# The first two sums of an output tail go from VectorE to GpSimd

### What does this kernel compute?

```python
x = x + xattn(layernorm(x), ctx_1024, Wq, bq, Wk, bk, Wv, bv)
# ffn(layernorm(x)), added to x:
gate_logits = jnp.einsum('bsd,de->bse', x, gate_w) + gate_b
weights, indices = jax.lax.top_k(gate_logits, 2)
weights = jax.nn.softmax(weights, axis=-1)
h = jnp.einsum('bsd,edh->ebsh', x, w1) + b1[:, None, None, :]
xh, gh = jnp.split(h, 2, axis=-1)
out_e = jnp.einsum('ebsf,efd->ebsd', silu(gh) * xh, w2) + b2[:, None, None, :]
sel = jnp.take_along_axis(jnp.transpose(out_e, (1, 2, 0, 3)), indices[..., None], axis=2)
ffn = jnp.sum(sel * weights[..., None], axis=2)
```

### What does the change do?

GpSimd makes the sums of the first two parts. VectorE makes all products, and the sums of the last two parts. Each product on VectorE now counts up `first_ready`, which GpSimd waits for; the sums of the last two parts count up a semaphore of their own, and SyncE waits for the one or the other.

```diff
+ON_GPSIMD = 2
...
             for c, (first, end) in enumerate(BACK):
-                sp.wait_ge(res_ready, c + 1)
+                sp.wait_ge(res_ready if c < ON_GPSIMD else res_ready_v, c % ON_GPSIMD + 1)
                 sp.dma_start(out_t[:, first:end, :], res[:, first:end, :]).then_inc(out_done, 16)
...
             for c, (first, end) in enumerate(BACK):
                 v.wait_ge(y_in_s[c], 16)
                 for t in range(first, end):
-                    st.done(stt(res[:, t, :], y_in[:, t, 0, :], tok[:, 6, t:t + 1], x1_sb[:, t, :], ALU.mult, ALU.add))
-                st.settle()
-                v.wait_ge(second_ready, end)
-                tt(res[:, first:end, :], res[:, first:end, :], y_in[:, first:end, 1, :], ALU.add).then_inc(res_ready, 1)
+                    stt(res[:, t, :], y_in[:, t, 0, :], tok[:, 6, t:t + 1], x1_sb[:, t, :], ALU.mult, ALU.add).then_inc(first_ready, 1)
+                if c >= ON_GPSIMD:
+                    v.wait_ge(first_ready, end)
+                    v.wait_ge(second_ready, end)
+                    tt(res[:, first:end, :], res[:, first:end, :], y_in[:, first:end, 1, :], ALU.add).then_inc(res_ready_v, 1)
...
+            for first, end in BACK[0:ON_GPSIMD]:
+                p.wait_ge(first_ready, end)
+                p.wait_ge(second_ready, end)
+                tt(res[:, first:end, :], res[:, first:end, :], y_in[:, first:end, 1, :], ALU.add).then_inc(res_ready, 1)
```

More of the change, by code:

```diff
@@ L299, in build @@
         y_in_s = [sem(f"y_in{c}") for c in range(4)]
-        p_ready, second_ready, res_ready, out_done = (sem(n) for n in ("p_ready", "second_ready", "res_ready", "out_done"))
+        p_ready, first_ready, second_ready, res_ready, res_ready_v, out_done = (
+            sem(n) for n in ("p_ready", "first_ready", "second_ready", "res_ready", "res_ready_v", "out_done"))
         block = ctx.enter_context(nc.Block())
```

### What does the profiler show before the change?

The page is one execution under the profiler, slowest core; times in us unless marked ns, Lnnn a source line. Parts: engine busy times, 40 slices in busy tenths (PEclk is TensorE's granted clock), DMA queues, the critical chain, the costliest instruction groups (busy, mean ns, idle before and its releaser), DMA issues.

```text
span 266.6 us, 4816 instructions
## 1 busy us (share of the span) xinstructions
PE 206.1 (77%) x1454; PEld 189.2 (71%) x1454; DVE 155.8 (58%) x410; ACT 93.4 (35%) x230; POOL 130.8 (49%) x199
## 2 busy tenths in 40 slices
PE   8999988999990066699959996698799869969100
PEld 6898967998980054699849986598798759959100
DVE  4882898799968885344524644354475244435246
ACT  0562651111517594333323333233233123223043
POOL 0000453257730007567776676858588857684300
PEclk9965999999997559979986999989999777997855
DMA  7999300000015521101211121111111112122085
GB/s 215 299 334 323 94 2 0 0 2 0 2 25 210 163 92 38 43 20 44 44 46 32 30 41 38 49 31 40 41 41 39 47 34 39 39 39 41 20 319 154
DMA packets 14270, 20.74 MB, mean 78 GB/s; under 512 B 2672, under 2 KB 9360, under 8 KB 14224
## 3 DMA queue, kind: packets, MB, share of 16 engines
q1 hardware_dynamic: 9872, 14.06, 16.7%
q0 software_dynamic: 3008, 5.87, 9.4%
q10 hardware_dynamic: 1376, 0.64, 1.0%
HBM read 15.61 MB, written 4.95 MB: 77 GB/s over the span
## 4 chain that ended last, share of the span: by engine, by line
PE 42%; POOL 18%; issue 14%; DVE 13%; DMA 6%; another core or an unknown queue 3%; ACT 1%; DVEq 1%; POOLq 1%; SPq 0%
POOL y_rows L902 8%; POOL spec L884 7%; PE bank L1138 5%; PE bank L938 4%; PE bank L990 4%; PE bank L991 4%; PE bank L1128 4%; PE bank L953 3%; PE bank L975 2%; PE bank L1124 2%; PE bank L1125 2%; DMA spec<-xn_rows,lists_now 2%; DMA xq<-y_rows 2%; PE bank L1010 2%
## 5 line engine op out<-in xcount | busy, mean ns | idle before, releaser
L468 ACT ACTIVATE prod<-bank,b_col 128x256 f32<-128x256 f32 x84 | 38.0, 475 | 95.4 <-PE bank L1128 76.7
L1138 PE MATMUL bank<-w_sb,prod 128*128 128x128 f32 x336 | 49.3, 295 | 15.3 <-DVE prod L792 10.7
L1138 PEld LDWEIGHTS bank<-w_sb,prod 128*128 128x128 f32 x336 | 43.1, 202 | 20.4 <-DVE prod L792 14.5
L792 DVE SCALAR_TENSOR_TENSOR prod<-bank,b_col,prod 128x256 f32<-128x256 f32 x84 | 37.9, 481 | 32.5 <-ACT prod L468 18.6
L1124 PE MATMUL bank<-xT_hi,w_hi 128*128 128x256 f32 x168 | 53.3, 317 | 0.0
L1125 PE MATMUL bank<-xT_hi,w_lo 128*128 128x256 f32 x168 | 51.1, 304 | 0.0
L1128 PE MATMUL bank<-xT_lo,w_hi 128*128 128x256 f32 x168 | 51.0, 303 | 0.0
L902 POOL DMA_INDIRECT y_rows<-spec,lists_now x42 | 43.4, 1034 | 10.0 <-issue 8.2
L884 POOL DMA_INDIRECT spec<-xn_rows,lists_now x40 | 41.0, 1024 | 9.2 <-issue 8.7
L1124 PEld LDWEIGHTS bank<-xT_hi,w_hi 128*128 128x128 f32 x168 | 36.1, 215 | 0.2
L1125 PEld LDWEIGHTS bank<-xT_hi,w_lo 128*128 128x128 f32 x168 | 36.0, 214 | 0.0
(11 more groups left out here) (177 smaller groups left out, 340.1 us busy)
## 6 DMA issues: line engine op xcount, KB each, us to landing
xq<-in_L_ffn_w SPq DMA_DIRECT2D x2, 1024.0 KB, 5.1
xq<-y_rows SPq DMA_DIRECT2D x2, 640.0 KB, 5.2
xq<-in_x SPq DMA_DIRECT2D x2, 512.0 KB, 6.0
x_sb<-in_L_ffn_w SPq DMA_DIRECT2D x1, 1024.0 KB, 12.0
w_spare<-in_L_ffn_w SPq DMA_DIRECT2D x1, 1024.0 KB, 12.9
xn_rows<-xq SPq DMA_DIRECT2D x4, 256.0 KB, 2.3
xq<-y_rows SPq DMA_DIRECT2D x2, 384.0 KB, 4.8
const<-const_table SPq DMA_DIRECT2D x1, 675.0 KB, 10.4
```

The source lines that it names most:

```text
L468: nc.scalar.activation(silu[:, c, :], bank[:, c, XT:2 * XT], ACT.Silu, bias=b1_col[:, e * 2 * FC + FC + c:e * 2 * FC + FC + c + 1]).then_i ...
L792: stt(act[:, c, :], bank[:, c, 0:XT], b1_col[:, e * 2 * FC + c:e * 2 * FC + c + 1], silu[:, c, :], ALU.add, ALU.mult).then_inc(act_ready, 1)
L1138: last = mm(bank[:, 5 + h, 0:D], act[:, c, h * P:(h + 1) * P], w2_sb[:, e * FC + c, :], start=(c == 0), stop=(c == FC - 1))
```

### How long did it take before?

| | before |
|---|---|
| time, median of 3 runs | 266.62 us (266.18 to 272.98) |
| profiled execution, own time | 268.39 us |
| profiled execution, span of the trace | 266.6 us |
| VectorE busy | 155.8 us (58%) |
| ScalarE busy | 93.4 us (35%) |
| GpSimd busy | 130.8 us (49%) |
| last scatter lands to end of span | 253.0 to 266.6 us |

### What was predicted before the run?

The tail behind the loop was taken to bound the span, with VectorE the longer engine. Of 1.39 us of sums taken from VectorE, 0.63 would be gained, bringing 266.6 to near 266.0 us, range 265.3 to 267.0.

### Faster or slower?

The edit cost 1.4% of the run time.

| | before | after |
|---|---|---|
| time, median of 10 runs | 269.4 us (266.18 to 272.98) | 271.63 us (267.86 to 273.71) |
| ratio after to before | | 1.0139, 95% interval 1.0079 to 1.02 |
| profiled execution, own time | 268.39 us | 275.13 us |
| profiled execution, span | 266.6 us | 273.3 us |
| issue of the first load of the tail | 253.02 | 256.27 |

The kernel became slower by about 1.4%, some 3.7 us. The ratio leaves out runs disturbed by a second, slower state, which is why it isn't the quotient of the two medians. Three of the 6.7 us between the two spans stand ahead of the tail, where both kernels issue the same instructions: over the eight traces of this study the first load of the tail was issued anywhere from 249.7 to 257.0 us. So the tail is measured here from that load, in which TensorE has no part.

A forecast was written before the change was run, and what follows sets the result against it.

The forecast's parts named there:

- The last store keeps its 2.5 us: End of the tail: the last store still lands some 2.5 us after its issue, and SyncE's store order costs nothing.
- VectorE's third sum would start 0.63 us earlier: Tail on VectorE: third sum starts near 261.25 instead of 261.88, bound by ScalarE's tenth product; the rest of 1.39 us becomes waiting.
- Contention as the way to a slower time: GpSimd's sums against VectorE's products: twice as long for 1.75 us of overlap, third sum at 262.6, time about 267.4 us.
- GpSimd needs about 1.6 us for 640 columns: GpSimd's second sum: from 1.28 us for 512 columns, about 1.6 us for 640, running 259.65 to 261.25.
- Within 2%: Whole kernel time: chance 0.97 of a change within 2%, 0.01 of faster and 0.02 of slower by over 2%.

### Why was the prediction wrong?

The main cause of the slower time is GpSimd's DRAIN. A DRAIN is the instruction with which each engine closes the kernel's block; GpSimd's is over 7.7 to 7.8 us after the last instruction of GpSimd, and all engines wait for it. Before the change that last instruction was a scatter, ended 1.3 us ahead of the first load of the tail, and the DRAIN was over 7 us ahead of the other engines. The change put the second sum last, ended 9.0 us behind the first load: 10.4 us later, 7 of which were slack. The tail, from the issue of the first load of the results to the end of the span, grew from 13.6 to 17.0 us, 3.4 us, and the kernel by 1.4% (0.8% to 2.0%), about 3.7 us. The 17.0 add up with no held product of VectorE in them: 5.7 us until the second part's data are there, 1.7 for ScalarE's products of it, 1.6 for GpSimd's sum, 7.8 for the DRAIN, and 0.2. Left out alone, the DRAIN took the changed kernel's tail from 17.0 to 14.3 us; in the kernel before, a GpSimd sum of one cell in that place, with no sum moved, made it 17.5 and 17.6 us; the same with a DRAIN put ahead of it made it 13.5.

Point by point:

- **"The last store keeps its 2.5 us", and with it the span ends.** This step failed. The prediction gave a reduction of 0.63 us, to 266.0 us, because it took the last store for the end of the program and had no term for GpSimd's end. The store path did end some 2.3 us behind the last sum, but SyncE then waited another 2.5 us for GpSimd's DRAIN. Behind the last scatter the chain of waits of the kernel before didn't show that engine, as it was then off the path; the instructions booked to the block's end did, with 9.8 us for one DRAIN.
- **VectorE's third sum would start 0.63 us earlier.** This step failed too: counted from the first load the third sum started after 10.0 us, before the change after 8.9. Part of that was data: the second part landed 5.7 instead of 5.1 us after the first load. The rest was contention: one product of VectorE took 1.63 us instead of 0.35, held while GpSimd's second sum ran. With the DRAIN at the end left out, the data landed as before, and the third sum started 1.27 us behind ScalarE's tenth product (264.27 against 263.0). By an estimate it would, without the held products, have started 263.0 - 254.70 = 8.3 us after the first load, 0.6 earlier than the 8.9 of before. That would be the gain that was forecast; no run had both of GpSimd's sums without the contention.
- **Contention as the way to a slower time.** The prediction named it, with products twice as long for 1.75 us and the third sum 0.7 us later (262.6 instead of 261.88). Its size was right. With the DRAIN at the end left out, two products were held, 1.7 us in all, the third sum started 0.7 us later and the tail was 0.7 us longer (14.3). Its form was another: not each product was slower, but one was held at each of GpSimd's sums until that was over. And it isn't what set the end of the changed kernel. There only one product was held, 1.3 us, as the second part's data came (261.99) just when GpSimd's first sum was over (261.94).
- **GpSimd needs about 1.6 us for 640 columns.** It took 1.61 us. This held.
- **Within 2%.** The ratio of 1.014 lies there, but on the other side of 1 than was forecast, and the 271.6 us lie outside the range. Half of the distance from 266.0 to 271.6 is not of the change: over ten runs the kernel before has a median of 269.4 us, not the 266.6 of three that the sum started from.

What the runs leave open is whole times: the first load of the tail came at 249.7 to 257.0 us in the traces of the same instructions, which is more than any effect here. The kernel with the one cell and the early DRAIN had the tail of before and still a ratio of 1.0086. Put on one line with the granted clock, by an estimate from 18 runs, it stands 1.1 us above the kernel before (standard error 0.6) and the one with the cell alone 4.5 us (0.7), which fits their tails. So the size of 3.4 us is that of the tails; how much of the 1.4% lies ahead of the tail in the changed kernel isn't settled.

### What carries over to other kernels?

An engine that is idle at the end isn't always free: ask what its queue still does before the program may end, and read the instructions booked to the block's end, not only the chain of waits. GpSimd had 7 us of slack behind its last scatter, and anything put there moves its DRAIN along. If it must work late, let an explicit DRAIN run first under other waits (14.6 us instead of 17.0 here). It holds up what stands behind it until it is over, here until 6.4 us after the first load. And see that VectorE has no work with two inputs in SBUF beside GpSimd's sums.

### What did the runs show of the hardware?

**The DRAIN on GpSimd.** It was over 7.7 to 7.8 us after GpSimd's last instruction in every kernel in which it was the first behind the scatters, be that instruction a scatter, a sum of 384 or 640 columns, or one of a single cell. With a DRAIN done earlier, the last one was over 0.1 us after the sum before it. The work behind the 7.7 us doesn't go on by itself: in the changed kernel GpSimd was idle for 6 us between the last scatter and the first sum, and the DRAIN at the end was no shorter for it. What it does in this time no run showed; whether it belongs to the scatters or gathers wasn't tried, as no kernel here ran without them. The other engines have nothing like it: in the changed kernel ScalarE's and VectorE's DRAINs (1537 and 597 ns) were over within 0.1 us of their last instruction, and SyncE's took 13 ns.

**A product held for the whole of a GpSimd sum.** Of the changed kernel, VectorE's products by line, and the one of them that stood out in the timeline of a narrow window:

```profile
L824 DVE SCALAR_TENSOR_TENSOR ctx_sb<-xq,tok,x_sb x16: 340/346/1626, 259.8 to 267.5; 128x128 f32<-128x128 f32 x16
```

```profile
263.83 1.63 DVE L824 SCALAR_TENSOR_TENSOR ctx_sb<-xq,tok,x_sb 128x128 f32<-128x128 f32 x1
```

The product before it started at 263.56, ahead of GpSimd's sum (263.70), and kept its 0.35 us. This one started behind it and ended at 265.46, 0.15 us after the sum. It isn't a slowing in proportion: one instruction waits out the rest of the sum, and those behind it have their usual length again. In the kernels without the DRAIN at the end and with the early one the longest products (1.62 us) also ended 0.15 us after a sum of GpSimd. With the DRAIN left out the first sum held one too: started at 259.80, it took 0.79 us and ended 0.15 us after that sum (259.46 + 0.98 = 260.44). The Trainium skill, "SBUF — State Buffer", section "Who interferes with whom", says that a VectorE instruction with two SBUF inputs contends with a GpSimd instruction that reads SBUF, that their shared pair of ports is "an exclusive lock", and that the order of issue decides who blocks. By that rule each product (two SBUF inputs) that starts behind a sum waits for its end, and the trace agrees, with 1.63 us in place of 0.35.
